# A graph attention kernel: the first batch prepared in six PSUM banks by two engines, its adjacency transposes moved, the tail reordered by halves

**Trace summary.** The page is one execution under the profiler, slowest core; times in us unless marked ns, Lnnn a source line. Parts: engine busy times, 40 slices in busy tenths (PEclk is TensorE's granted clock), DMA queues, the critical chain, the costliest instruction groups (busy, mean ns, idle before and its releaser), DMA issues.

```text
span 470.2 us, 13182 instructions
## 1 busy us (share of the span) xinstructions
PE 423.0 (90%) x5440; PEld 322.2 (69%) x5440; DVE 372.5 (79%) x848; ACT 258.8 (55%) x425; POOL 99.5 (21%) x161
## 2 busy tenths in 40 slices
PE   4587879999998999999998999999998999699981
PEld 3475769765977669765977679676977676675731
DVE  0248898987889978998889978998989979977803
ACT  2455665473664765566655666566755655354332
POOL 0100001140102501134102600134112610132242
PEclk9889989999999999999999999999999999799997
DMA  8992787989399959988499959978599749935011
GB/s 235 239 260 93 160 246 172 229 225 272 77 237 230 239 166 204 241 212 244 128 247 230 235 152 213 265 190 236 140 235 236 189 142 231 242 68 135 14 34 45
DMA packets 89212, 89.21 MB, mean 190 GB/s; under 512 B 6721, under 2 KB 80961, under 8 KB 89153
## 3 DMA queue, kind: packets, MB, share of 16 engines
q1 hardware_dynamic: 88432, 88.04, 75.7%
q10 hardware_dynamic: 720, 0.33, 0.2%
HBM read 84.15 MB, written 4.19 MB: 188 GB/s over the span
## 4 chain that ended last, share of the span: by engine, by line
PE 64%; DVE 21%; issue 6%; ACT 6%; POOL 1%; DMA 1%; ACTq 0%; DVEq 0%; POOLq 0%
PE h_ps L327 19%; PE bank_u L341 16%; PE s_ps L305 5%; PE s_ps L307 5%; PE s_ps L306 5%; DVE score L660 4%; DVE p_t L670 4%; PE bank_e L267 3%; ACT score L471 3%; PE bank_e L290 2%; PE bank_e L258 2%; DVE adj_t L682 2%; DVE square L693 2%; PE bank_e L354 2%; PE bank_u L354 1%
## 5 line engine op out<-in xcount | busy, mean ns | idle before, releaser
L660 DVE CUSTOM_DVE_ANT_0 score<-score,maskadd 128x1024 f32<-128x1024 f32 x64 | 78.2, 1221 | 47.9 <-ACT score L471 47.8
L475 ACT ACTIVATE score<-score,neg_max 128x1024 f32<-128x1024 f32 x64 | 73.6, 1150 | 74.9 <-DVE neg_max L660 74.9
L341 PE MATMUL bank_u<-adj_t,x 128*128 128x512 f32 x240 | 107.0, 593 | 1.6 <-ACT x L497 1.4
L471 ACT ACTIVATE score<-s_ps 128x1024 f32<-128x1024 f32 x64 | 65.4, 1022 | 66.0 <-PE s_ps L307 65.6
L327 PEld LDWEIGHTS h_ps<-x_rep,p_t 32*128 32x128 f32 x3072 | 91.0, 188 | 13.4 <-issue 12.6
L327 PE MATMUL h_ps<-x_rep,p_t 32*128 32x129 f32 x3072 | 98.2, 275 | 1.0 <-issue 1.0
L670 DVE STREAM_TRANSPOSE p_t<-score 128x1024 f32<-128x1024 f32 x64 | 77.6, 1212 | 4.3 <-ACT score L475 3.7
L341 PEld LDWEIGHTS bank_u<-adj_t,x 128*128 128x128 f32 x240 | 44.8, 190 | 50.6 <-issue 46.4
L682 DVE STREAM_TRANSPOSE adj_t<-adj_quad 128x1024 f32<-128x1024 f32 x64 | 78.8, 1233 | 0.2
L305 PE MATMUL s_ps<-xs_hi 128*128 128x512 f32 x128 | 60.7, 474 | 5.7 <-DVE xs_lo L701 4.5
L588 POOL TENSOR_SCALAR var_eps<-mv 128x4 f32<-128x4 f32 x32 | 10.2, 317 | 221.0 <-DVE mv L711 220.7
(11 more groups left out here) (68 smaller groups left out, 473.5 us busy)
## 6 DMA issues: line engine op xcount, KB each, us to landing
adj_nat<-in_adj_dram SPq DMA_DIRECT2D x64, 512.0 KB, 6.3
adj_quad<-in_adj_dram SPq DMA_DIRECT2D x128, 256.0 KB, 5.0
x_rep<-in_x_dram SPq DMA_DIRECT2D x96, 128.0 KB, 5.7
out_dram<-z SPq DMA_DIRECT2D x64, 64.0 KB, 1.8
x_nat<-in_x_dram SPq DMA_DIRECT2D x60, 64.0 KB, 4.1
x_nat<-in_x_dram ACTq DMA_DIRECT2D x4, 64.0 KB, 2.7
b_sb<-in_L_gnn_bias_dram SPq DMA_DIRECT2D x2, 64.0 KB, 7.5
wa_sb<-in_L_gnn_W_a_dram ACTq DMA_DIRECT2D x1, 64.0 KB, 2.5
```

Of the source, the lines that this page charges most:

```text
L341: mm = pe.matmul(dst[:], x1[:, m, :], adj_t[:, (j * 2 + half) % RING, m, :], start=(m == 0), stop=(m == T - 1))
L471: nc.scalar.activation(score[:, i % 2], s_ps[:], ACT.Prelu, alpha=SLOPE).then_inc(leaky_ready, 1)
L475: nc.scalar.activation(score[:, i % 2], score[:, i % 2], ACT.Exp, scale=-1.0, bias=neg_max[:, j % 2, i:i + 1]).then_inc(exp_ready, 1)
L660: nc.vector.tensor_tensor_reduce(score[:, i % 2], score[:, i % 2], maskadd[:, i % 2], -1.0, TOP, ALU.add, ALU.min, neg_max[:, j % 2, i:i + ...
```

**Starting point.**

- Median of 3 runs: 473.57 us (472.65 to 473.73)
- Profiled execution: time, span: 472.01 us, 470.2 us
- PE busy: 423.0 us (90%)
- DVE busy: 372.5 us (79%)
- ACT busy: 258.8 us (55%)
- 64 adjacency transposes on DVE (L682): 78.8 us, 1233 ns each
- First scores matmul on the chain: starts at 24.12 us

**Computes.**

```python
Xp = x @ W_a                                   # per batch
A = Xp @ Xp^T;  mag = norm(A, axis=2)
e = leaky(A / (mag * mag^T), slope -0.2)
att = softmax(where(adj > 0, e, -9e15), axis=2)
x = layernorm(x + elu(att @ x + bias0))
x = layernorm(x + adj @ (x @ weight) + bias1)
```

**Change tried.** In the first batch the small stages use six banks: e and u, and the four attention banks, which are not yet in use. VectorE takes the copies of the second halves of xT, xp and xpT and scales the second half of xp. The loads of the first x are divided between two queues by row groups. Eight small matmuls on the identity precede the first transposes. Adjacency transposes start at the last tile of batch 0 (before: at its fourth); in batches 1 to 4 the last tile makes two. The probability transposes of batch 0 come one tile later, and its attention with them. After the last scores, the last attention comes ahead of batch 6's projections, and batch 7 loads its adjacency in an order by which each half of the aggregation covers one half of the output rows, so that a projection waits for one half's copy. Batch 7's result is kept in x1b, not z.

```diff
-    for b, item in zip("eueueueueue", (("xT", 0, 0), ...
+    for b, item in (("e", ("xT", 0, 0)), ("u", ("xT", 0, 1)), ("h0", ("xp", 0, 0)), ("h1", ("xp", 0, 1)), ("h2", ("gram", 0, 0)),
+                    ("e", ("xpT", 0, 0)), ("u", ("xpT", 0, 1)), ("h0", ("y", 0, 0)), ("h1", ("y", 0, 1)),
+                    ("h2", ("xsT", 0, 0)), ("h3", ("xsT", 0, 1))):
...
+    for b, item in (("s0", ("w", B - 2, 0)), ("s1", ("w", B - 2, 1)), ("u", ("n", B - 1, 0)), ("e", ("n", B - 1, 1)),
+                    ("h0", ("w", B - 1, 0)), ("h1", ("w", B - 1, 1))):
...
+    for k in range(B * T):
+        j, i = k // T, k % T
+        n = 0 if k < T - 1 else 2 if 1 <= j <= 4 and i == T - 1 else 1
+        turns.append(range(done, done + n))
+        done += n
+    rest = range(done, B * T)
...
+                if j == B - 1:
+                    for u in range(2):
+                        first = (c % 2 * 2 + u) * QN + c // 2 * P
+                        for q in (0, 2, 1, 3):
+                            sp.dma_start(adj_quad[q * S:(q + 1) * S, n % QUAD, u],
+                                         adj[j, first:first + P, q * QN:(q + 1) * QN]
+                                         .rearrange("(b r) k -> r b k", r=S)).then_inc(quad_in[n % QUAD], 16)
+                    return
...
 project(j, half)
-                taken(("n", j, 0))
-                taken(("n", j, 1))
+                taken(("n", j, half))
+                if j < B - 1:
+                    taken(("n", j, 1 - half))
...
 TensorE
+            for n in range(8):
+                pe.matmul(bank["e"][:, 0:P], ident[:], ident[:], start=True, stop=True)
...
+            prep_xpT(0, 0)
             prep_gram(0)
-            for g in range(2):
-                prep_xpT(0, g)
+            prep_xpT(0, 1)
...
+            attend(B - 1, 1, 0, C)
             for half in range(2):
                 project(B - 2, half)
-            attend(B - 1, 1, 0, C)
...
 ScalarE
+            load_x(act, 0, (1, 3))
             act.dma_start(wa_sb[:], w_a).then_inc(wa_in, 16)
-            load_x(act, 0, 1)
...
+            take_xT(0, 0)
+            take_xp(0, 0)
+            take_xpT(0, 0)
             take(("gram", 0, 0), gram[:])
-            for g in range(2):
-                take_xpT(0, g)
-            for g in range(2):
-                scale_xp(0, g)
+            scale_xp(0, 0)
...
 VectorE
+            take(("xT", 0, 1), xp_t[:, HT:T, :])
+            take(("xp", 0, 1), xp[:, HT:T, :])
+            take(("xpT", 0, 1), xp_t[:, HT:T, :])
             for g in range(2):
                 norm_squares(0, g)
             row_mask(0, 0)
+            dve.wait_ge(rmag_ready, 2)
+            for r in range(HT, T):
+                last = nc.vector.tensor_scalar(xp[:, r, :], xp[:, r, :], rmag[:, r:r + 1], None, ALU.mult)
+            last.then_inc(xs_second, 1)
...
+                    if j == 0 and i > 0:
+                        transpose_p(j, i - 1)
                     if i == 7:
                         finish_attention(j, 0)
-                    if j * T + i >= LAG:
-                        transpose_adj(j * T + i - LAG)
-                    transpose_p(j, i)
+                    for m in turns[j * T + i]:
+                        transpose_adj(m)
+                    if j > 0 or i == T - 1:
+                        transpose_p(j, i)
...
-            for m in range(B * T - LAG, B * T):
+            for m in rest:
                 transpose_adj(m)
-            for half in range(2):
-                finish_layer1(B - 2, half)
-            statistics1(B - 2, 0)
             finish_attention(B - 1, 1)
+            finish_layer1(B - 2, 0)
             add_residual0(B - 1, 1)
             statistics(h, 0, B - 1, 1)
-            statistics1(B - 2, 1)
+            finish_layer1(B - 2, 1)
+            for half in range(2):
+                statistics1(B - 2, half)
```

More of the change, by code:

```diff
@@ L30, in gnn_kernel @@
     QUAD = 2
-    LAG = 3
     def first_row(t):
         return (t % HT) * QN + (t // HT) * P
-    uses = {"e": [], "u": []}
-    for b, item in zip("eueueueueue", (("xT", 0, 0), ("xT", 0, 1), ("xp", 0, 0), ("xp", 0, 1), ("gram", 0, 0), ("xpT", 0, 0),
-                                       ("xpT", 0, 1), ("y", 0, 0), ("y", 0, 1), ("xsT", 0, 0), ("xsT", 0, 1))):
+    uses = {b: [] for b in ("e", "u", "h0", "h1", "h2", "h3", "s0", "s1")}
+    for b, item in (("e", ("xT", 0, 0)), ("u", ("xT", 0, 1)), ("h0", ("xp", 0, 0)), ("h1", ("xp", 0, 1)), ("h2", ("gram", 0, 0)),
+                    ("e", ("xpT", 0, 0)), ("u", ("xpT", 0, 1)), ("h0", ("y", 0, 0)), ("h1", ("y", 0, 1)),
+                    ("h2", ("xsT", 0, 0)), ("h3", ("xsT", 0, 1))):
         uses[b].append(item)
@@ L58, in gnn_kernel @@
             uses["u"].extend((("n", j - 1, 0), ("n", j - 1, 1)))
-    for b, item in zip("ueueue", (("w", B - 2, 0), ("w", B - 2, 1), ("n", B - 1, 0), ("n", B - 1, 1), ("w", B - 1, 0), ("w", B - 1, 1))):
+    for b, item in (("s0", ("w", B - 2, 0)), ("s1", ("w", B - 2, 1)), ("u", ("n", B - 1, 0)), ("e", ("n", B - 1, 1)),
+                    ("h0", ("w", B - 1, 0)), ("h1", ("w", B - 1, 1))):
         uses[b].append(item)
     place = {item: (b, n) for b in uses for n, item in enumerate(uses[b])}
+    turns = []
+    done = 0
+    for k in range(B * T):
[4 more added lines that the diff above has]
+    rest = range(done, B * T)
     with ExitStack() as ctx:
@@ L113, in gnn_kernel @@
         h_ps = psum("h_ps", [P, Q, 512])
-        bank = {"e": psum("bank_e", [P, 512]), "u": psum("bank_u", [P, 512])}
+        bank = {"e": psum("bank_e", [P, 512])[:], "u": psum("bank_u", [P, 512])[:]}
+        for a in range(Q):
+            bank[f"h{a}"] = h_ps[:, a, :]
+        for a in range(2):
+            bank[f"s{a}"] = s_ps[:, a * 512:(a + 1) * 512]
         wa_in, w1_in, b0_in, b1_in = sem("wa_in"), sem("w1_in"), sem("b0_in"), sem("b1_in")
@@ L118, in gnn_kernel @@
         quad_in = [sem(f"quad_in{r}") for r in range(QUAD)]
-        x_in = [[sem(f"x_in{r}_{g}") for g in range(2)] for r in range(RING)]
+        x_in = [sem(f"x_in{r}") for r in range(RING)]
         rep_in = [sem(f"rep_in{g}") for g in range(Q - 1)]
@@ L143, in gnn_kernel @@
         out_ready = sem("out_ready")
-        rmag_ready, xs_ready = sem("rmag_ready"), sem("xs_ready")
+        rmag_ready, xs_ready, xs_second = sem("rmag_ready"), sem("xs_ready"), sem("xs_second")
         rtotal_ready = sem("rtotal_ready")
@@ L156, in columns, with quad_count, load_x @@
             return flat[:, j % 2].rearrange("p (q t i) -> p t q i", q=Q, t=T)[:, g * HT:(g + 1) * HT]
[L158 to L162, removed]
+        def quad_count(n):
+            return sum(Q * 16 if r < (B - 1) * Q else 2 * Q * 16 for r in range(n % QUAD, n + 1, QUAD))
+        def load_x(eng, j, groups):
+            for q in groups:
+                eng.dma_start(x_nat[q * S:(q + 1) * S, j % RING, :, 0:F], rows(x, j, q, 0, T)).then_inc(x_in[j % RING], 16)
         @block.sync
@@ L186, in store_out @@
                 for q in range(Q):
-                    sp.dma_start(rows(out, j, q, half * HT, (half + 1) * HT), z[q * S:(q + 1) * S, half * HT:(half + 1) * HT, :]).then_inc(out_done[half], 16)
-            load_x(sp, 0, 0)
+                    src = x1b if j == B - 1 else z
+                    sp.dma_start(rows(out, j, q, half * HT, (half + 1) * HT), src[q * S:(q + 1) * S, half * HT:(half + 1) * HT, :]
+                                 ).then_inc(out_done[half], 16)
+            load_x(sp, 0, (0, 2))
             load_nat(0)
             load_nat(1)
-            load_x(sp, 1, 0)
-            load_x(sp, 1, 1)
+            load_x(sp, 1, range(Q))
             load_nat(2)
-            load_quad(0)
             load_nat(3)
@@ L198, in _ @@
                 load_rep(0, n)
-            load_quad(1)
+            load_quad(0)
             sp.dma_start(b0_sb[:], bias0.broadcast_to([P, F])).then_inc(b0_in, 16)
@@ L214, in _ @@
                         load_nat(k + NAT)
[L215 to L219, removed]
+                    if k == 2:
+                        load_quad(1)
+                    for m in turns[k] if k < B * T else ():
+                        if m % 2 == 1 and m // 2 + QUAD < B * Q:
+                            sp.wait_ge(adjt_ready, m + 1)
+                            load_quad(m // 2 + QUAD)
                     if i == 4 and j + 2 < B:
@@ L223, in _ @@
                             sp.wait_ge(x_used, j * 2)
-                        for g in range(2):
-                            load_x(sp, j + 2, g)
+                        load_x(sp, j + 2, range(Q))
                     if i == 7 and 2 <= j <= B + 1:
@@ L246, in prep_xT @@
                 dst, full = open_bank(("xT", j, g))
-                pe.wait_ge(x_in[j % RING][g], (j // RING + 1) * Q * 16)
+                pe.wait_ge(x_in[j % RING], (j // RING + 1) * Q * 16)
                 for t in range(HT):
@@ L262, in prep_gram @@
                 dst, full = open_bank(("gram", j, 0))
-                taken(("xp", j, 0))
```

(91 more changed lines are left out.)

**Outcome.** Faster: a run takes 1.3% less time than it did.

The changed kernel took 467.97 us (median; 463.89 to 470.04) against 473.11 us for the kernel before in the same comparison: ratio 0.9869, 95% interval 0.9831 to 0.9906 (the quotient of the two medians is 0.9891, inside that interval). It is faster by about 1%, and the time lies inside the predicted range. Its profiled execution took 467.07 us with a span of 465.3 us (before 472.01 and 470.2).

A forecast was written before the change was run, and what follows sets the result against it. The tensor engine was taken to bound the middle batches, and chains through several engines the start, first batch and tail. Terms 1.5 + 2.5 + 2.8 - 1 = 5.8 us saved, perhaps some tenths more: 467.3 us, range 463.5 to 470.5.

The forecast's parts named there:

- the tail: From the last tile's scores to the end: moved projections and a projection freed from one copy of u, together 2.8 us saved.
- The term for the order: Tail: batch 6's two projections, 1.13 and 0.89 us, moved behind the last attention, fall into the normalisation wait; 2 us saved.
- The other term: Tail: the second half's copy of u no longer precedes the first projection; 0.59 us with its 0.25 us of issue.
- The start: Before the first scores: scalings of xp, 2.45 us on the chain, divided between two engines; 1.2 to 1.7 us saved, summed as 1.5.
- the tacit one: Start: an unstated assumption about when loads land, given no term or size in the prediction.
- The second step: Start: pace of the first matmuls; the prediction gave it no term or size.
- copies on two engines and in separate banks: Start: claimed to save little more, since the tensor engine fills most of that chain; no size given.
- The first batch: Batch 0: adjacency transposes leave, up to 6 us of vector time lets probabilities be ready sooner; 2.5 us saved.
- 1 us given back: Batches 1 to 4: transposes reappear, and two ahead of the last probability transpose make attention wait; 1 us lost in all.
- The rival: Batches 1 to 4: double transposes and just-in-time operands stop the tensor engine, first batch gains nothing; about 477 us, slower 0.04.

**Why the prediction was right, and where its steps missed.**

The forecast was 467.3 us, the time 467.97. That they lie so close is luck: the sum came out because its terms missed in opposite directions, and the executions of the changed kernel range from 463.89 to 470.04 us. The direction and, in the main, the mechanism of the tail were read rightly.

**The main cause is the tail: 3.95 of the 4.90 us between the two profiled spans.** With the tail's edits alone the kernel took 468.98 us against 472.91, and from the last tile to the end every kernel with the whole new tail took 43.67 to 43.69 us, those with the old one 47.63 and 47.67. The forecast had 2.8 us. The term for the order was mis-sized: it counted the two projections that stood ahead of the last attention, 2.0 us, and not the wait in front of them. In the kernel before, aggregation ended at 431.11 us, then came a copy of u (0.59 us) and 0.25 us of issue, before the first of those projections began at 431.97. Projections, copy and issue together make 2.88 us, and with the order alone changed the tail fell by 3.02. The forecast had the two projections fall into the wait for the normalisation. They do so in the main: before, the tensor engine idled 1.44 us there, less than their 1.98, and from the attention's end to the second half of the aggregation it took 449.86 - 441.40 = 8.46 us before and 446.35 - 437.50 = 8.85 after. The other term, the projection that waits for half of the copies, was forecast at 0.84 us and measured 0.93.

**The start was forecast at 1.5 us and gave 0.17 in the profiled execution.** Two steps failed, and both are terms put at nothing. The first is the tacit one that loads would come no later than before; only the queueing of scaling and copies was summed. The change issues the first two adjacency tiles, 1 MB, at 1.64 us (before at 2.57), just ahead of the third load on ScalarE's queue. That load was wa, and it landed at 9.05 us, while the first transposes ended at 7.23. With those two tiles, and all that SyncE issues behind them, held back until x and wa were in, the projection began at 7.31 us, not 9.10, the first scores started at 20.43 us, not 23.95, and the kernel took 464.81 us. With wa moved ahead of x the wait went to x, which landed at 9.42 us, and the kernel took 470.16 us: it is the load behind the big ones that waits, not the weights. The Trainium skill, "DMA: Bandwidth & Descriptors", section "Issuing engines are not separate DMA queues", says that transfers started by different engines run on the same 16 DMA engines and interleave. The trace agrees: wa, behind two loads of x on ScalarE's queue, took 7.39 us to land with SyncE's loads in flight and 3.9 us without.

The second step is the pace of the first matmuls. From the first projection's start to the first scores the kernel before took 24.12 - 8.25 = 15.87 us; with the new preparation and the loads held back it took 20.43 - 7.31 = 13.12 us, 2.75 us less. Of this the scaling is 1.17 us (2.45 to 1.28) and the projection's sixteen matmuls 1.02 us (3.05 to 2.03); all other copies, banks and waits together are 0.56 us, so the forecast that copies on two engines and in separate banks save little held. The projection of the kernel before and the sixteen matmuls with the loads held back:

```profile
8.25 1.92 PE L258 MATMUL bank_e<-wa_sb,xp_t 128*128 128x128 f32 x8
7.31 2.02 PE L292 MATMUL h_ps<-wa_sb,xp_t 128*128 128x128 f32 x16
```

Eight took nearly as long as sixteen. With wa loaded first the same sixteen took 3.75 us at a granted clock of 0.50, so the kernel before began its projection at the pace of the lower level, although its column shows 1.00: its trace has no record of the clock before 10.5 us. Its tensor engine had begun work at 4.83 us; with the eight small matmuls on the identity it began at 1.55. The forecast gave these eight no term. That they brought the 1.02 us is argued from this order of events; no run leaves them out.

**Part of the gain at the start is lost to the clock, and not in every execution.** In the profiled execution of the changed kernel the tensor engine idled 1.86 us until 9.10 while it waited for wa, and the granted clock then fell from the upper of its two levels, 2.4 GHz, to the lower, 1.2. Windows of 1 us, changed kernel, the clock being the third number from the end and the first number in parentheses the matmuls:

```profile
10.00:11.00 1.00, 1.00 (x8) 1.00 (x7) 0.00 (x0) 0.58 (x1) 0.00 (x0) 0.63 1.02 302
11.00:12.00 1.00, 1.00 (x6) 1.00 (x6) 0.11 (x1) 0.00 (x0) 0.00 (x0) 0.50 1.09 325
```

The same windows of the kernel whose adjacency tiles come later:

```profile
10.00:11.00 1.00, 1.00 (x11) 1.00 (x10) 0.07 (x1) 0.47 (x1) 0.00 (x0) 1.00 1.22 220
11.00:12.00 1.00, 1.00 (x10) 0.83 (x9) 0.00 (x0) 0.27 (x1) 0.00 (x0) 1.00 1.33 225
```

The projection took 2.75 us in the first and 2.02 in the second, the gram matmuls 2.31 and 1.79. With only the tail undone, wa landed late as well (the projection began at 8.56 us), but the clock did not fall before 17 us and the first scores started at 21.85 us. With the first batch's transposes put back they started at 20.91. So the same start comes out between 20.9 and 24.0 us. That goes with the spread of times: the changed kernel took 463.89 us at a mean clock of 0.976 and 467.07 to 470.04 at 0.966 to 0.970.

**The first batch: 2.5 us forecast, less 1 us given back.** In the profile batch 0 is 2.39 us shorter and batch 1 is 0.82 us longer. The sizes come out, but by another path than the forecast, by which the probabilities would be ready sooner. The tensor engine's wait for the first transposed probabilities of batch 0 grew, from 1.1 to 1.6 us. What fell is its wait for xs_lo, the operand of the next batch's first scores, at the boundary. The kernel before, 60 to 75 us (who waited for whom, total, times, longest):

```profile
PE s_ps L305 <- DVE xs_lo L701: 3.0, 1, 3.0
```

The changed kernel in the same window:

```profile
PE h_ps L363 <- DVE p_t L727: 2.1, 1, 2.1
PE s_ps L341 <- DVE xs_lo L758: 0.6, 1, 0.6
```

From the last tile's scores to the next batch's first it is 3.0 us in both (61.06 to 64.08, and 58.51 to 61.52); in the changed kernel the attention of batch 0, which came one tile later, fills 2.5 us of it:

```profile
58.42 2.51 PE L363 MATMUL h_ps<-x_rep,p_t 32*128 32x129 f32 x80
61.52 0.47 PE L341 MATMUL s_ps<-xs_hi 128*128 128x512 f32 x1 [0.59 <-DVE xs_lo L758]
```

With transposes and attention put back, batch 0 took 39.77 us again, and the boundary shows the wait of 3.0 us for xs_lo again. No run moves the transposes or the attention by itself, so how much the lighter vector engine adds is open.

What is given back is given back at this one place, and not in the double transposes of batches 1 to 4: batch 3 took 52.55 us with one more transpose and 52.56 before. In batch 1 the attention waits 2.1 us for the last probability transpose, which moving it by one tile had put behind the sums of the attention and an adjacency transpose. So most of the 2.4 us that the boundary gave up comes back behind it. Batch 1 is longer by only 0.82 us because the tensor engine was busy 51.22 us of it before, at a mean clock of 0.97, and 49.68 us after, at 1.00.

Whether the net gain holds over executions is open. Batches 0 and 1 together took 90.44 to 93.31 us in four traces with the moved transposes and 92.10 to 93.72 in four without; and with them put back the kernel took 464.10 us, not the 468.8 us or more that I had expected.

**After batch 1 a little is lost.** The lead of 1.74 us at batch 2 is 0.95 at the last tile: 0.57 of it goes at 403 us, where both kernels idle some 3.9 us for a probability transpose and then run at the lower clock until between 409 and 410 us; the one that resumes earlier works longer at it (attention 5.54 us, before 5.33; projection 1.44 us, before 1.09).

**The rival, a slower kernel by stops of some 2 us in each of batches 1 to 4, did not come.** In the two profiled executions batches 2 to 4 differ by at most 0.03 us. In two other traces with the double transposes batch 4 did take 54.07 and 54.11 us, against 52.57 before; but these 1.5 us were lost by the scores of the batch's last tile, ahead of its two transposes, and their cause is open.

**What stays open.** The tail alone brought 3.9 us, start and first batch alone 4.25, both together 5.14 (by the ratio's interval 4.4 to 8.0). They do not add up; the start's 3 us of scatter is enough for it, but four executions of the changed kernel are too few to show that it is the reason.

**What to carry to other kernels.**

To price an instruction that is moved off the chain, take the time from the end of the work before it to its own end, with the copies and waits that it brings along, not its own duration. When loads are re-divided between queues, list what is in flight at each issue: a small load that starts everything belongs ahead of the large ones on all queues. Here, with the large loads held back, the first projection began 1.0 to 1.8 us earlier than in the three traces that had the same start without this; the 3.5 us by which the first scores came earlier than in the changed kernel's trace hold the clock's fall as well. When engine time falls at a place that was rearranged, look at which wait fell there and whether it comes back at the next boundary. Where a start leaves the tensor engine idle for some 2 us, look at several executions before reading a gain off one trace.

**What the runs showed of the hardware.**

The granted clock fell after idle stretches of the tensor engine, with a delay, and whether it fell after a given wait differs between traces. In the changed kernel the engine had worked again from 9.10 us, after 1.86 us of idleness, when the clock fell between 10 and 11 us. Four kernels with the moved transposes have the same wait of 2.1 us at the start of batch 1; behind it the clock fell in the one with only start and first batch changed and in the one with the weights first, and did not in the changed kernel and in the one with the adjacency tiles later. The windows of 60 to 75 us, first with only start and first batch changed:

```profile
60.00:75.00 15.00, 12.83 (x187) 11.69 (x188) 13.83 (x27) 7.17 (x10) 1.59 (x4) 0.89 0.23 60
```

and with the adjacency tiles later:

```profile
60.00:75.00 15.00, 12.89 (x235) 11.51 (x237) 13.83 (x26) 9.26 (x15) 1.60 (x4) 1.00 0.44 95
```

The Trainium skill, "TensorE: Matmul & The Clock Gate", section "What's actually happening", says that recent activity of the engine sets the clock and that idleness brings it to half. The trace agrees as to the two levels, 1.00 and 0.50, and in that the falls at the start of the changed kernel follow idle stretches (1.86 us until 9.10, 3.07 us until 20.52).
